# A delta-rule transformer layer: turned tokens read straight into values and keys, and a triangular join in opposite corners of the array

**Profiler page.** How to read it: one execution, slowest core, us unless ns; L and a number is a source line. 1 busy time by engine, 2 the same in 40 slices (tenths; PEclk the granted TensorE clock), 3 DMA queues, 4 the chain that set the end, 5 groups by cost and what they waited for, 6 DMA issues and landing times. The chain is left out here.

```text
span 2243.9 us, 58371 instructions
## 1 busy us (share of the span) xinstructions
PE 2124.5 (95%) x21537; PEld 1488.1 (66%) x21560; DVE 1988.2 (89%) x4323; ACT 1371.3 (61%) x3891; POOL 1083.5 (48%) x1539
## 2 busy tenths in 40 slices
PE   5899999999999999999999999999999998868998
PEld 3576767777767676776767676767676766643544
DVE  8999999999999999999999999999999986467786
ACT  5566666666666666666766767665656554214655
POOL 2545454545445454545454545454545443125554
PEclk8999999999999999999999999999999998788999
DMA  5222333333333333333443333432222222140000
GB/s 141 60 72 74 82 80 76 85 81 85 85 84 81 76 83 89 90 91 90 94 92 92 94 92 96 87 83 61 64 59 52 66 47 60 28 155 18 20 25 29
DMA packets 455176, 169.16 MB, mean 75 GB/s; under 512 B 378310, under 2 KB 433894, under 8 KB 454380
## 3 DMA queue, kind: packets, MB, share of 16 engines
q1 hardware_dynamic: 454892, 165.43, 30.4%
HBM read 83.30 MB, written 56.90 MB: 62 GB/s over the span
## 5 line engine op out<-in xcount | busy, mean ns | idle before, releaser
L1491 DVE SCALAR_TENSOR_TENSOR d_y<-bank,d_cw,d_y 128x508 f32<-128x508 f32 (+2 forms) x576 | 421.4, 732 | 5.5 <-ACT d_y L1253 0.6
L851 POOL TENSOR_SCALAR d_ms<-d_sso 128x4 f32<-128x4 f32 x64 | 14.5, 226 | 538.6 <-ACT d_junk L1392 538.6
L799 POOL TENSOR_TENSOR d_Gm<-cst,gh 128x512 f16<-128x512 f32 x128 | 131.0, 1044 | 183.6 <-DVE d_ohl L1658 180.4
L1260 ACT ACTIVATE d_th<-d_y 128x512 f32<-128x512 f32 x192 | 121.1, 630 | 128.0 <-DVE d_y L1497 104.6
L834 POOL TENSOR_TENSOR d_V<-d_tok,d_kinv 128x640 f32<-128x640 f32 (+1 forms) x128 | 146.9, 1168 | 60.2 <-issue 58.2
L1253 ACT ACTIVATE d_y<-bank,d_cw 128x512 f32<-128x512 f32 x192 | 131.1, 683 | 60.9 <-PE bank L917 58.9
L1664 DVE SCALAR_TENSOR_TENSOR x<-bank,x 128x512 f32<-128x512 f32 x128 | 87.3, 682 | 88.9 <-PE bank L1064 88.9
L881 POOL TENSOR_SCALAR d_K<-d_tok,d_Em 128x96 f32<-128x96 f32 x256 | 160.8, 642 | 0.1
L1302 ACT ACTIVATE d_tok<-bank 128x384 f32<-128x384 f32 x256 | 125.5, 490 | 41.1 <-PE bank L933 37.4
L1382 ACT ACTIVATE d_Dl<-bank 128x384 f32<-128x384 f32 x128 | 62.2, 490 | 116.1 <-PE bank L1040 116.1
L1377 ACT ACTIVATE d_thg<-bank 128x384 f32<-128x384 f32 x128 | 62.0, 484 | 108.1 <-PE bank L1028 107.9
(11 more groups left out here) (337 smaller groups left out, 6612.9 us busy)
## 6 DMA issues: line engine op xcount, KB each, us to landing
normed<-d_ohl SPq DMA_DIRECT2D x64, 384.0 KB, 3.8
lt_blocks<-d_LT SPq DMA_DIRECT2D x64, 256.0 KB, 2.5
d_fw<-turned_gate_w SPq DMA_DIRECT2D x32, 256.0 KB, 3.2
d_XT<-x_blocks SPq DMA_DIRECT2D x128, 64.0 KB, 2.4
d_X<-x_blocks SPq DMA_DIRECT2D x128, 64.0 KB, 2.4
d_fw<-turned_val_w SPq DMA_DIRECT2D x32, 256.0 KB, 3.1
d_fw<-turned_out_w SPq DMA_DIRECT2D x32, 256.0 KB, 2.8
d_st<-in_L_attn_Wg_dram SPq DMA_DIRECT2D x16, 384.0 KB, 4.0
```

The source lines that it names most:

```text
L799: nc.gpsimd.tensor_tensor(Gm[:, w, :, :], over(U, 1, B), over(gh[:, w, n, :], 2, P), ALU.mult).then_inc(s["Gm_ready"], 1)
L1260: nc.scalar.activation(th[:, :, :], y[(st.p + j) % 2][:, :, :], ACT.Tanh).then_inc(s["tanh_done"], 1)
L1491: nc.vector.scalar_tensor_tensor(out=yy[:, :, tap:], in0=pp[:, :, 0:P - tap], scalar=cw[:, ds(st.kp, 1), t, 3 - tap], in1=yy[:, :, tap:], ...
```

**Old kernel.**

| what | value |
|---|---|
| time, median of 3 | 2251.04 us (2247.32 to 2253.84) |
| the profiled execution | 2245.72 us, span 2243.9 us |
| TensorE (PE) busy | 2124.5 us, 95% |
| VectorE (DVE) busy | 1988.2 us, 89% |
| ScalarE (ACT) busy | 1371.3 us, 61% |
| GpSimd (POOL) busy | 1083.5 us, 48% |
| values on GpSimd (L834), keys on GpSimd (L881) | 146.9 us, 160.8 us |
| 200 to 600 us: PE, DVE, ACT, POOL busy | 390.75, 375.04, 257.71, 206.15 us |
| granted clock in that stretch | 1.00 |
| an output product of one unit (18 matmuls) in one step | 1048.05 to 1051.93 us |

**Task.**

```python
q = _l2norm(_causal_conv_silu(h @ Wq)) * DK ** -0.5      # DK = 96
k = _l2norm(_causal_conv_silu(h @ Wk))
v = _causal_conv_silu(h @ Wv)                            # DV = 192
def step(S, inp):                                        # over the 512 tokens
    q_t, k_t, v_t, g_t, b_t = inp
    S = S * exp(g_t)
    delta = (v_t - k_t @ S) * b_t
    S = S + outer(k_t, delta)
    return S, q_t @ S
o = o * rsqrt(mean(o * o) + EPS) * norm_weight * silu(h @ Wg)
x = x + o.reshape(B, T, VAL_DIM) @ Wo
```

**Patch.** ScalarE reads each turned tile from bank 2 four times: two parts of the values, the keys, and the queries' squares; `tok` and its copies go, and `K2` gets a second buffer. The last three turns move behind the second join, the first one ahead of it, and the projections ahead of the first join. In both joins, two of the four sequences work in one 64x64 corner of the array and two in the opposite one; their operands are moved to the other 64 partitions by DMA (`LJ`, `XJ`).

```diff
+            def turned_join(n, q):
+                past(sp, "x21_done", n)
+                past(sp, "LT_ready", B * n + B)
+                sp.dma_start(LJ[HB:P, :, :], LT[q][0:HB, 2:B, HB:P]).then_inc(s["LJ_in"], 16)
+            def halves(n):
+                past(sp, "X_ready", 7 * n + 7)
+                sp.dma_start(XJ[HB:P, :, :], X[0:HB, 0, 2:B, :]).then_inc(s["XJ_in"], 16)
+                sp.dma_start(XJ[0:HB, :, :], XT[HB:P, 2:B, HB:P]).then_inc(s["XTJ_in"], 16)
...
             def y_join(st):
                 hold(pe, s["X_ready"], 7 * st.n + 7)
-                for i in range(B):
-                    last = nc.tensor.matmul(lev[HB:P, 2 * P + i * HB:2 * P + (i + 1) * HB], LT[st.p][:, i, HB:P], X[:, 0, i, :], start=True, stop=True)
+                past(pe, "LJ_in", 16 * st.n + 16)
+                past(pe, "XJ_in", 16 * st.n + 16)
+                for i in range(2):
+                    at = slice(2 * P + i * HB, 2 * P + (i + 1) * HB)
+                    nc.tensor.matmul(lev[HB:P, at], LT[st.p][0:HB, i, HB:P], X[0:HB, 0, i, :], start=True, stop=True)
+                    last = nc.tensor.matmul(lev[0:HB, at], LJ[HB:P, i, :], XJ[HB:P, i, :], start=True, stop=True)
                 last.then_inc(s["yps_done"], 1)
...
-                turn(0)
                 if c == 0:
                     proj(1, 2, 6)
                     proj(1, 3, 6)
+                    proj(1, 4, 6)
                     y_32(st)
...
+                    x_32(st)
+                    for part in range(1, 6):
+                        proj(2, part, 6)
+                    if len(units(n)) == 1:
+                        output(st, 0, 1)
+                else:
+                    proj(1, 2, 6)
+                    y_32(st)
+                    proj(1, 3, 6)
                     proj(1, 4, 6)
-                    turn(1)
                     x_32(st)
                     proj(1, 5, 6)
+                    for part in range(6):
+                        proj(2, part, 6)
+                    turn(0)
...
                 y_join(st)
...
-                turn(2)
                 if c == 0:
-                    for part in (1, 2, 3):
-                        proj(2, part, 6)
+                    turn(0)
+                    if len(units(n)) == 1:
+                        output(st, 1, 2)
                 x_join(st)
...
-                gates(st, 0)
-                if len(units(n)) == 2:
+                if not units(n) or c == 0 and len(units(n)) == 1:
+                    turn(1)
+                    gates(st, 0, (0,))
+                    turn(2)
+                    gates(st, 0, (1,))
+                    turn(3)
+                elif len(units(n)) == 1:
+                    output(st, 0, 1)
+                    turn(1)
+                    output(st, 1, 2)
+                    turn(2)
+                    gates(st, 0)
+                    turn(3)
...
             def tokens(st, i):
...
-                nc.scalar.activation(tok[st.pm][:, i, :], bank[2][:, 0:QKV], ACT.Copy).then_inc(s["tok_read"], 1)
+                for at, lo, hi in ((V_AT, 0, VM), (VE_AT, VM, DV)):
+                    last = nc.scalar.activation(V[q][:, i, lo:hi], bank[2][:, at:at + hi - lo], ACT.Copy, scale=kinv[:, i:i + 1])
+                if i == B - 1:
+                    last.then_inc(s["V_ready"], 1)
+                nc.scalar.activation(K2[q][:, i, :], bank[2][:, K_AT:K_AT + DK], ACT.Copy, scale=Em[q][:, i, P - 1:P]).then_inc(s["K2_ready"], 1)
+                past(a, "tok_read", B * m - B + i + 1)
+                nc.scalar.activation(sq[:, i, :], bank[2][:, Q_AT:Q_AT + DK], ACT.Square, accum_out=ss[:, i:i + 1]).then_inc(s["tok_read"], 1)
...
                                  (R_, copy_yj), (R_, lambda: read_qs(0)), (R_, join), (R_, lambda: read_qs(1)), (n == NS - 1, lambda: copies(1)), (n == NS, lambda: exponential(1)),
+                                 (P_, lambda: tanh(st, 1)), (P_, lambda: tap0(st, 2)), (T_, lambda: tokens(st, 0)), (T_, lambda: tokens(st, 1)), (True, lambda: heads(1)),
+                                 (T_, lambda: tokens(st, 2)), (T_, lambda: jobs(1)), (True, lambda: heads(2)), (R_, lambda: gate_tanh(0)), (T_, lambda: tokens(st, 3)),
```

More of the change, by code:

```diff
@@ L89 @@
     const_ready wa_ready wg_ready wide_ready wo_ready
-    proj_done tap0_done tail_done corr_ready conv_done tanh_done silu_done tok_done tok_read ss_done kappa_done V_ready
+    proj_done tap0_done tail_done corr_ready conv_done tanh_done silu_done tok_done tok_read  kappa_done V_ready
     Gm_ready dif_done E_ready Em_ready key_done Dn_ready qk_done LT_ready PT_ready
     L_moved rec_done Xb_ready X_stored XT_stored X_loaded block_in
+    LJ_in XJ_in XTJ_in
     ks_done qs_done W_ready qs_read yps_done Y16_ready Y_ready xps_done X_ready x21_done XT_ready
@@ L115, in delta_tiles @@
         "Y32": sb("Y32", [P, B, HB // 2]),
-        "YJ": sb("YJ", [P, B, HB]),
+        "YJ": sb("YJ", [P, 2, HB]),
         "X": sb("X", [P, 2, B, HB]),
@@ L589, in stage_delta_rule @@
         share = sb("share", [P, 3, B, 3])
-        tok = [sb(f"tok{q}", [P, B, QKV]) for q in range(2)]
         sq = sb("sq", [P, B, DK])
@@ L612, in stage_delta_rule @@
         Dl = sb("Dl", [P, B, DV])
-        K2 = sb("K2", [P, B, DK])
+        K2 = [sb(f"K2{q}", [P, B, DK]) for q in range(2)]
         thg = sb("thg", [P, 2 * DV])
@@ L625, in stage_delta_rule @@
         onT = [sb(f"onT{q}", [P, 2 * 6, P], F16) for q in range(2)]
+        LJ = sb("LJ", [P, 2, HB])
+        XJ = sb("XJ", [P, 2, HB])
         ones = sb("ones", [P, P])
@@ L635, in stage_delta_rule @@
         Wq = [tile[:, :, :].rearrange("p b v -> p (b v)")[:, 0:D] for tile in (on, O, gate, Q)]
-        RT = K2[:, :, :].rearrange("p b d -> p (b d)")[:, 0:KC * NSET].rearrange("p (k n) -> p k n", k=KC)
+        RT = K2[1][:, :, :].rearrange("p b d -> p (b d)")[:, 0:KC * NSET].rearrange("p (k n) -> p k n", k=KC)
         bqb = PT
@@ L776, in step @@
                     load_go(st.k + 1)
+                if st.recur:
+                    turned_join(st.n, st.p)
                 if st.turn:
@@ L780, in step @@
                         next_weights(i + 1)
+                if st.recur:
+                    halves(st.n)
                 if st.output:
@@ L817, in key_decay @@
                 hold(pool, s["Dn_ready"], 5 * m + 5)
+                nc.gpsimd.tensor_scalar(sse[:, :], nsse[:, :], -1.0, None, ALU.mult).then_inc(s["kappa_done"], 1)
+                past(pool, "V_ready", m)
+                hold(pool, s["kappa_done"], 4 * m + 1)
+                nc.gpsimd.tensor_tensor(kinv[:, :], sse[:, :], phalf[:, :], ALU.pow).then_inc(s["kappa_done"], 1)
                 past(pool, "Em_ready", m)
                 past(pool, "PT_ready", m - 1)
+                past(pool, "K2_ready", B * m - B)
                 nc.gpsimd.tensor_tensor(Em[q][:, :, :], over(cst[:, C_NU:C_NU + P], 1, B), over(Dn[:, :], 2, P), ALU.mult).then_inc(s["kappa_done"], 1)
-                nc.gpsimd.tensor_scalar(sse[:, :], nsse[:, :], -1.0, None, ALU.mult).then_inc(s["kappa_done"], 1)
                 past(pool, "E_ready", m + 1)
-                hold(pool, s["kappa_done"], 4 * m + 2)
+                hold(pool, s["kappa_done"], 4 * m + 3)
                 nc.gpsimd.tensor_tensor(Em[q][:, :, :], E[:, :, :], Em[q][:, :, :], ALU.mult).then_inc(s["Em_ready"], 1)
[L825 to L835, removed]
             def low_o(k):
@@ L864, in step @@
                         set_weights(nc, pool, ss_, at, t["eg"], t["first"][0], t["second"][0], wt)
+                if n == -1:
+                    key_decay(m, st.pm)
                 if st.project:
@@ L872, in step @@
                         nc.gpsimd.tensor_copy(bqb[:, :, :], over(bq[:, :], 2, P)).then_inc(s["const_ready"], 1)
-                if st.turn:
[L874 to L879, removed]
-                    for i in range(B):
[L881 to L889, removed]
+                if st.turn and st.recur:
+                    key_decay(m, st.pm)
+                if st.recur and st.project:
+                    past(pool, "low_ready", n)
+                    exponents(n + 2)
+                if st.turn:
+                    past(pool, "tok_read", B * m + B)
                     nc.gpsimd.tensor_scalar(epsq[st.pm][:, :], ss[:, :], EPS, EPS * DK * NORM, ALU.add, ALU.mult).then_inc(s["kappa_done"], 1)
@@ L1011, in x_join @@
                 hold(pe, s["Y_ready"], 2 * st.n + 2)
-                for i in range(B):
-                    last = nc.tensor.matmul(lev[0:HB, 2 * P + i * HB:2 * P + (i + 1) * HB], YJ[:, i, :], XT[:, i, HB:P], start=True, stop=True)
+                past(pe, "XTJ_in", 16 * st.n + 16)
+                for i in range(2):
+                    at = slice(3 * P + i * HB, 3 * P + (i + 1) * HB)
+                    nc.tensor.matmul(lev[0:HB, at], YJ[HB:P, i, :], XT[HB:P, i, HB:P], start=True, stop=True)
+                    last = nc.tensor.matmul(lev[HB:P, at], YJ[0:HB, i, :], XJ[0:HB, i, :], start=True, stop=True)
```

(67 more changed lines are left out.)

**Forecast.** TensorE was taken to set the pace in the 64 delta-rule steps (98% busy between 200 and 1800 us). 102 us added and 77 removed made 25 us slower: 2275 us, 2215 to 2325 in 8 of 10 cases.

**Effect.** The edit cost 4.5% of the run time.

The changed kernel takes 2350.56 us (median; 2348.91 to 2356.34) beside 2250.21 us before: a ratio of 1.045, 95% interval 1.0432 to 1.0469. It is slower by 100 us. The profiled execution took 2356.34 us, with a span of 2354.6 us.

What follows compares the result with a forecast made beforehand.

Steps and rivals of the forecast that it cites:

- The wait ahead of the first join: TensorE ahead of the first join: projections now put before it cover the 28.4 us wait; with smaller waits, some 30 us removed.
- The waits that were added: TensorE waiting for ScalarE's read of the turned tile: 55 us in first steps of a head, 42 us in 42 others.
- The joins: Products in small 64-column tiles on TensorE: 0.25 us off each of 128 joins, 32 us removed.
- The relief of VectorE: GpSimd loses about 300 us of off-path work; less crowding of VectorE and its shorter waits may give 15 us.
- the way to the other side: Added waits only replace TensorE's waiting for VectorE; joins and removed waits count in full: near 2200 us; chance of faster 0.32.

**Why the prediction was right in direction and wrong in size.**

The forecast was 2275 us (2215 to 2325), 25 us slower. The kernel took 2350.56 us, 100 us slower.

The main cause was foreseen. ScalarE works through its list in order, and the reading of the first turned tile stands behind the copy of the second join, a tanh and a tap; the bank holds one tile, so TensorE's second turn waits. With that reading alone moved up in the list, behind the copy of the first join, the kernel took 2250.63 us in place of 2350.56 us. These 100 us are as much as the whole loss.

What failed is the sum. The largest miss is the gain of some 30 us ahead of the first join; a cost of the clock, one of the projections and one of the products behind the joins stood at nothing; and too few later steps were counted.

- **The wait ahead of the first join**, 28.4 us in the trace of before (some 30 us with smaller ones), was taken off as TensorE's loss. It was idle time of the weight loads. TensorE's own products waited there 3.7 us, in 14 of the 56 steps. In a later step (the second to the fourth of a head) the two products ahead of the join took 0.43 us and the join started 0.53 us after them: 0.10 us lost, not 0.51. In the changed kernel the join still starts 0.09 us late (10.27 us, two products of 0.11 us after 9.96 us). So by this row some 4 us were there to gain.
- **The waits that were added** were forecast at 2.9 us in the first step of a head and about 1 us in a later one. The trace shows about 3.0 us (the last join product started at 1074.14 us and the turn at 1077.25 us, and 0.15 us lie between such starts without a wait) and 1.19 us. These sizes nearly held. But the forecast counted 42 later steps, those between 200 and 1800 us, where 16 heads have 48. So the two come to some 105 us in place of 88. That all added waits were forecast at 97 us and moving the first reading gave back 100 us is in part chance: that move also gave back the low clock, and it left 1.6 us of wait in each first step.
- **The low clock after the long wait** was not in the sum. After about 3.0 us without work the granted clock was 0.55 for 3.8 us, against 1.00 around it. With the wait filled by twelve products of no use the clock stayed at 1.00, and the kernel took 2337.45 us: filling the wait was worth about 13 us.
- **The projection's new wait** was not in the sum. One projection now follows sooner on the use of its bank, and TensorE's products wait there 12.7 us between 200 and 1800 us (13.6 us with the first reading moved up).
- **The product behind each join** was not in the sum. The product that reads the state takes 0.76 us from its start to the next one, where it took 0.65 us behind a projection. With the old joins in the new order it takes 0.75 us (1017.19 to 1017.94 us), so this comes with the order and not with the corners. Two in each of 48 later steps are about 10 us, an estimate; why a product is slower there is not shown.
- **The joins**, 32 us, were sized nearly right: TensorE saves 0.61 - 0.38 = 0.23 us at each, 29 us at 128. Of these 16 came at the end: with the joins put back as they were the changed kernel took 2366.61 us. The first steps did not change in length, as the changed join has two copies behind it on ScalarE where one stood, and the second turn waits for what follows them.
- **The relief of VectorE** was forecast at 15 us. TensorE's own products waited 23.5 us before for what VectorE makes, between 200 and 1800 us (blocks, their products, the gate):

```profile
PE bank L982 <- DVE d_Y L1520: 13.8, 26, 1.1
PE bank L975 <- DMA d_X<-x_blocks: 6.0, 8, 1.3
PE bank L1040 <- DVE d_gate L1600: 3.7, 4, 2.1
```

In the changed kernel these waits were 0.6 us (0.2 and 0.4), and 4.7 us (2.6 and 2.1) with the first reading moved up; those for the gate were gone in both. So the gain was there, and larger than forecast. VectorE was busy for 1988 us before and 1905 us after; whether its shorter work or the new order took these waits away, no run separates. In the changed kernel part of it is what the forecast named as the way to the other side: new waits took the place of waits for VectorE. This holds for some 23 us, not for the whole.

The sum, against the forecast of 25 us slower: some 26 us too much taken off ahead of the first join and 3 at the joins, and 17 too little put down for the added waits, 13 for the clock, 13 for the projection, 10 for the products behind the joins; 8 us the other way for VectorE. That is about the 75 us by which the forecast was too low. Each term is read in one window or in single steps, and they overlap, so the close agreement is in part chance.

Of the outcome, about 58 us belong to the later steps (16 heads, 1.12 + 1.25 + 1.25 us each by the distances of steps with and without the early reading) and about 44 us to the first ones (2.72 us each).

**What to carry to other kernels.**

When work moves to another engine's queue, ask not how long it takes there but what stands ahead of it, and what that waits for: here ScalarE sat idle in front of a tile that it could have read. A buffer of one tile ties the two lists together at each handover, so write both orders side by side for every branch of the program; the branch with the fewest products between two handovers pays most. Size a gain from the distances between starts on the busy engine, not from the idle time of its weight loads.

**What the runs showed of the hardware.**

Twelve products without use made the kernel 13 us faster. In the changed kernel TensorE stood about 3.0 us without work in the first step of a head, and in the one shown it ran at a granted clock of 0.55 for the next 3.8 us; after such a wait in two other heads, and after a wait of 1.6 us at the next turn with the first reading moved up, the granted clock was 1.00. Two 64x64 corners of the array in opposite places start 0.01 us apart, and four fp32 products of 64 columns took 0.38 us in them where 128x64 products took 0.61 us. A 96x192 product right behind such a join took 0.76 us to the next start, and 0.65 us behind a 128x512 one. Moving 32 KB between the two halves of the partitions took 1.8, 1.9 and 3.1 us from issue to landing (the list of DMA issues after, medians of the three moves that a step makes), and the first join's products waited for it only 4.5 us in all, in 11 steps between 200 and 1800 us.
